# Kept-key selection in pairs of fp16 elements, each rank written twice

## The diff under test

`places` holds every rank twice, side by side, and the steps, the ranks and the result of the comparison are all read or written with an innermost pair of elements that lie next to each other. To write both copies, the multiplication that makes `places` is done twice. `keepT` and `places` move from buffers of their own to the unused end of the region that holds `picks`.

```diff
+        keepT = spare16[:, spare_at:spare_at + 2 * SEQ].rearrange("p (t r) -> p t r", t=TPB)
+        places = spare16[:, spare_at + 2 * SEQ:spare_at + 6 * SEQ].rearrange("p (b t h i) -> p b t h i", b=BATCH, t=TPB, i=2)
...
-            every_step = steps16[:].unsqueeze(1).broadcast_to([P, TPB * HEADS, KEEP])
+            step_pairs = steps16[:].rearrange("p (k i) -> p k i", i=2).unsqueeze(1).broadcast_to(
+                [P, TPB * HEADS, KEEP // 2, 2])
...
-                return picks[:, row % 3, :, :, :].rearrange("p t h k -> p (t h) k")
+                return picks[:, row % 3, :, :, :].rearrange("p t h (k i) -> p (t h) k i", i=2)
...
-                return places[:, row, :, :].rearrange("p t h -> p (t h)").unsqueeze(2).broadcast_to(
-                    [P, TPB * HEADS, KEEP])
+                return places[:, row, :, :, :].rearrange("p t h i -> p (t h) i").unsqueeze(2).broadcast_to(
+                    [P, TPB * HEADS, KEEP // 2, 2])
...
-                nc.vector.tensor_tensor(picks_of(row), every_step, places_of(row), ALU.is_equal).then_inc(s_picks, 1)
+                nc.vector.tensor_tensor(picks_of(row), step_pairs, places_of(row), ALU.is_equal).then_inc(s_picks, 1)
...
-                    nc.vector.tensor_tensor(places[:].rearrange("p b t h -> p t b h"),
-                                            PS[:, 1, :].rearrange("p (t b h) -> p t b h", t=TPB, h=HEADS),
-                                            keepT[:].rearrange("p t (b h) -> p t b h", h=HEADS), ALU.mult).then_inc(s_places, 1)
-                    dve.wait_ge(s_places, 1)
+                    for i in range(2):
+                        nc.vector.tensor_tensor(places[:, :, :, :, i].rearrange("p b t h -> p t b h"),
+                                                PS[:, 1, :].rearrange("p (t b h) -> p t b h", t=TPB, h=HEADS),
+                                                keepT.rearrange("p t (b h) -> p t b h", h=HEADS),
+                                                ALU.mult).then_inc(s_places, 1)
+                    dve.wait_ge(s_places, 2)
```

More of the change, by code:

```diff
@@ L96, in program @@
         keep = sb("keep", [P, 2, SEQ], F16)
-        keepT = sb("keepT", [P, TPB, 2 * P], F16)
         keepT_ps = PS[:, 0, 0:SEQ].bitcast(F16).rearrange("p (t r) -> p t r", t=TPB)
-        places = sb("places", [P, BATCH, TPB, HEADS], F16)
         steps16 = sb("steps16", [P, KEEP], F16)
@@ L133, in program @@
         picks = spare16[:, kv_size:kv_size + 3 * pick_size].rearrange("p (b t h k) -> p b t h k", b=3, t=TPB, h=HEADS)
+        spare_at = kv_size + 3 * pick_size
+        keepT = spare16[:, spare_at:spare_at + 2 * SEQ].rearrange("p (t r) -> p t r", t=TPB)
+        places = spare16[:, spare_at + 2 * SEQ:spare_at + 6 * SEQ].rearrange("p (b t h i) -> p b t h i", b=BATCH, t=TPB, i=2)
         rec = sb("rec", [P, HEADS, 2])
@@ L1247, in _ @@
                     act.wait_ge(s_keepT_ps, 1)
-                    nc.scalar.copy(keepT[:], keepT_ps).then_inc(s_keepT, 1)
+                    nc.scalar.copy(keepT, keepT_ps).then_inc(s_keepT, 1)
                     for c in steps:
```

## The program it belongs to

```python
k_keep = max(1, int(tgt_len * SPARSITY))
rs_t = jnp.transpose(routing_scores, (0, 2, 1))
_, top_idx = jax.lax.top_k(rs_t, k_keep)
keep = keep.at[..., top_idx].set(True)
sparse = jnp.where(keep[:, :, None, :], attn, NEG_INF)
w = jax.nn.softmax(sparse, axis=-1)
out = jnp.einsum('bhqk,bhkd->bhqd', w, v)
```

## Where the time went without the edit

| what | value |
|---|---|
| median of three runs | 1193.51 us |
| profiled execution, its own time | 1193.61 us |
| profiled execution, span | 1191.7 us |
| DVE busy, 150 to 200 us | 44.83 of 50 us |
| PE busy, 150 to 200 us | 42.12 of 50 us |
| ACT busy, 150 to 200 us | 32.16 of 50 us |
| granted clock, 90 to 110, 110 to 150, 150 to 200 us | 0.67, 0.91, 1.00 |

### Its profile

The page is one execution under the profiler, slowest core; times in us unless marked ns, Lnnn a source line. Parts: engine busy times, 40 slices in busy tenths (PEclk is TensorE's granted clock), DMA queues, the critical chain, the costliest instruction groups (busy, mean ns, idle before and its releaser), DMA issues. The chain is left out here.

```text
span 1191.7 us, 23877 instructions
## 1 busy us (share of the span) xinstructions
PE 1042.3 (87%) x8787; PEld 538.2 (45%) x8787; DVE 929.6 (78%) x2038; ACT 744.1 (62%) x1218; POOL 563.7 (47%) x689
## 2 busy tenths in 40 slices
PE   6938888887769999999995898998977999999998
PEld 4425555553634444444442344444443444444443
DVE  7677898985867788877884788888866777877775
ACT  3654666664146666566662888888874666666664
POOL 6741355532536766666661011112113667666664
PEclk9856999997689999999996899999998999999999
DMA  7000000000066444775430000000007755557761
GB/s 240 2 0 2 2 2 2 2 2 2 1 144 140 97 99 98 142 144 120 96 72 0 2 2 2 1 2 2 2 2 144 144 118 112 112 119 150 153 129 42
DMA packets 46116, 78.94 MB, mean 66 GB/s; under 512 B 4553, under 2 KB 11409, under 8 KB 45617
## 3 DMA queue, kind: packets, MB, share of 16 engines
q1 hardware_dynamic: 46000, 77.41, 30.8%
HBM read 74.26 MB, written 3.15 MB: 65 GB/s over the span
## 5 line engine op out<-in xcount | busy, mean ns | idle before, releaser
L1916 POOL TENSOR_TENSOR stacks<-hid,hid_hi 128x512 f16<-128x512 f32 x256 | 295.4, 1159 | 210.1 <-ACT hid_hi L1832 210.1
L1842 ACT ACTIVATE PS<-PS,m_bg 128x512 f32<-128x512 f32 x256 | 169.0, 660 | 162.2 <-PE PS L1770 161.8
L1873 DVE TENSOR_TENSOR probs<-PS,w_wide 128x512 f32<-128x512 f32 x256 | 176.0, 688 | 92.9 <-ACT PS L1842 91.8
L1878 DVE SCALAR_TENSOR_TENSOR hid<-PS,m_bu,probs 128x512 f32<-128x512 f32 x256 | 192.3, 751 | 9.0
L1614 DVE TENSOR_REDUCE mz<-PS 128x2 f16<-128x512 f32 x256 | 165.4, 691 | 34.5 <-PE PS L1365 31.8
L1832 ACT CAST hid_hi<-hid 128x512 f16<-128x512 f32 (+1 forms) x272 | 165.8, 610 | 26.5 <-DVE hid L1878 25.9
L1545 ACT ACTIVATE probs<-PS 128x1024 f32<-128x1024 f32 x128 | 131.5, 1027 | 26.1 <-PE PS L1357 25.5
L321 POOL TENSOR_TENSOR var_eps<-moments,epsilon 128x2 f32<-128x2 f32 (+1 forms) x88 | 17.6, 200 | 222.7 <-DVE moments L1649 191.0
L1768 PE MATMUL PS<-x_hi,wg_hi 128*128 128x512 f16 x272 | 104.0, 382 | 16.1 <-PEq L515 8.3
L1784 PE MATMUL PS<-hid_hi,wd_hi 128*128 128x512 f16 x256 | 97.2, 380 | 8.4 <-POOL stacks L1916 8.4
L1769 PE MATMUL PS<-x_lo,wg_hi 128*128 128x512 f16 x272 | 104.1, 383 | 0.0
(11 more groups left out here) (229 smaller groups left out, 2056.3 us busy)
## 6 DMA issues: line engine op xcount, KB each, us to landing
w_wide<-w_scratch SPq DMA_DIRECT2D x128, 512.0 KB, 12.2
out_dram<-X SPq DMA_DIRECT2D x8, 256.0 KB, 17.7
w_wide<-wg_dram SPq DMA_DIRECT2D x1, 1088.0 KB, 7.8
w_wide<-wu_dram SPq DMA_DIRECT2D x1, 1088.0 KB, 10.1
w_wide<-wd_dram SPq DMA_DIRECT2D x1, 1088.0 KB, 10.2
w_scratch<-wT SPq DMA_DIRECT2D x16, 64.0 KB, 1.6
X<-x_dram SPq DMA_DIRECT2D x1, 768.0 KB, 5.2
sel<-sel_dram SPq DMA_DIRECT2D x1, 512.0 KB, 3.8
```

The lines of the kernel that those rows point to most:

```text
L1842: nc.scalar.activation(gate_shared if k == 0 else gate, gate, ACT.Silu, bias=m_bg[0:m, e:e + 1], scale=1.0 / WS).then_inc(s_silu, 1)
L1873: nc.vector.tensor_tensor(gw[:, r, :], PS[:, (cp + k) % 2, :], w_wide[:, cp, k - 1, :], ALU.mult).then_inc(s_gw, 1)
L1878: nc.vector.scalar_tensor_tensor(hid[:, r, :], PS[:, 2 + (cp + k) % 2, :], m_bu[:, e:e + 1], gw[:, r, :], ALU.add, ALU.mult).then_inc(s_hi ...
L1916: nc.gpsimd.tensor_tensor(hid_lo[:, r, :], hid[:, r, :], hid_hi[:, r, :], ALU.subtract).then_inc(s_hlo, 1)
```

## On the chip

Change in run time: -1.2%.

The kernel after takes 1179.47 us (median of four runs, 1178.56 to 1180.22), the kernel before 1193.38 us over four runs (1192.3 to 1194.33): a ratio of 0.9883, 95% interval 0.9866 to 0.9901, 13.9 us less. The profiled execution of after has a span of 1177.9 us, 13.8 less than before.

What follows compares the result with a forecast made beforehand. The prediction put the comparison on the loop of the kept-key stage, with TensorE waiting for the sum behind it. 14 x 0.96 = 13.4 us plus 1.0 for the first comparison, 14.4 off 1193.5, gave 1179 us, range 1173 to 1184.

Steps and rivals of the forecast that it cites:

- forecast at 1.8 to 1.9 us: Kept-key stage, DVE: the comparison of 3264 elements falls from 3.55 us to 1.8 to 1.9, some 1.7 less.
- the rival in which pairs gain nothing and their short runs cost time: Comparisons: two-element runs add 0.3 us in each of 15, the ranks 0.7; 1198.7 us, chance of slower 0.02.
- only part of the 1.7 us would come out: Steady steps: the sum also waits for the last product with the old values, ending near 179.1 us; DVE idles.
- The gain of a steady step: Kept-key stage: each step shrinks by TensorE's wait for the sum of the values, 0.96 us; 14 give 13.4 us.
- Ahead of the steps the forecast had 1.0 us: First comparison, ahead of the pipeline: saves 1.7 us, loses 0.7 to writing the ranks a second time.
- 14.4 us: Whole kernel: total gain forecast, 13.4 us from 14 comparisons between full steps and 1.0 from the first, off 1193.5.
- later stages only move forward: After the kept-key stage: all later stages start earlier and otherwise stay the same, no size given.

## Review

### Why the prediction held, and where its terms were off

The main cause, outright: with the ranks written twice, every operand of the comparison is read or written in adjacent fp16 pairs, and this took it from 3549 to 1848 ns. TensorE had waited in each steady step for the sum of the gathered values, which DVE does right behind the comparison; it no longer waits, and the steady step fell from 11.91 to 10.86 us. With 1.45 us won before the first full steps and less than 1.05 in each of the early ones, the kernel after is 13.80 us ahead where the steps end, of 13.9 us in all. With the comparison alone put back to unpaired reading, ranks still written twice, it took 3.55 us and the undisturbed step 11.91 us again.

- The comparison was forecast at 1.8 to 1.9 us, by the difference between an fp16 and an fp32 operation on 512 elements. It took 1.85, and the rival in which pairs gain nothing and their short runs cost time is out. A paired comparison of 1632 elements took 1000 ns, so each further element costs 0.52 ns, where unpaired, with the same rank read again and again (a step of zero), 3264 elements took 3549 ns. The Trainium skill, page "VectorE: DVE Perf Modes", section "What auto-detection actually checks", has VectorE take its double-rate mode 2×_1P if every tensor is 16-bit with a step of one or minus one; the trace agrees (1848 ns in pairs, 3549 with the step of zero).
- That only part of the 1.7 us would come out was forecast: the step loses TensorE's wait, and DVE idles for the rest, since the sum must also wait until TensorE has multiplied the softmax with the old values in the same buffer. Halving the paired comparison to 1.00 us left the step at 10.85 us and raised DVE's idle time from 0.56 to 1.41 us, which shows that this product now holds the sum, and not the comparison.
- The gain of a steady step was forecast slightly low. The forecast took TensorE's mean wait over 14 rows, 0.96 us, for every step. A steady step, with a listed wait of 0.99, lost 1.05: without the wait TensorE also starts the next matmul 0.06 us before the modelled end of the one ahead. The first three full steps lost 0.64 to 0.85, where the waits ran from 0.37 to 1.43 us. The time that DVE has free was by the forecast's sum 1.7 - 0.96 = 0.74 us and is 0.65: a second comparison that delayed the first by 0.81 us lengthened the step by 0.17.
- Ahead of the steps the forecast had 1.0 us, the first comparison's 1.7 less 0.7 for the second writing of the ranks. The first sum of values came 1.19 us earlier: 1.08 by these two terms (the second writing cost 0.62), and 0.11 that were there before the comparison.
- The forecast left TensorE's clock out. In the profiled execution of the kernel after, one steady step with a granted clock of 0.79 in its first 8 us took 12.19 instead of 10.85 us; the kernel before had no such step. No run isolated the clock, and why it fell there is open.
- That 14.4 us came so close to 13.9 is in part luck. Against the forecast's 0.96 a step, ten steady steps gave 0.9 us more in all and the time before the first full step 0.45 more, the three early steps gave 0.7 less, and the step with the low clock 1.2 less. Without that step's 1.34 us the lead in the traces would be 15.1 us.
- The forecast that later stages only move forward held: the lead was 13.80 us at the end of the steps and 13.8 at the end of the program.

### What to carry to other kernels

When an operation on 16-bit data takes longer per element than others on 16-bit data (here 3549 ns for 3264 elements, against 411 for 512 and, once paired, 1848 for 3264), look for the one operand that is read at a step of zero; storing that operand twice and comparing in pairs cost 0.62 us once here and took 1.70 us off each of 16 operations. Price the gain not by the operation but by what waits behind it: the next releaser in line, here a product that is ready 1.05 us before the old comparison would end and 0.65 us after the new one, says how much comes out. A step of the pipeline without the operation can name that releaser before anything is built: in the late step that has no comparison, DVE idled 2.04 us for this product before the sum. It did not give the size: in a steady step with the paired comparison, idle time and comparison together were 0.56 + 1.85 = 2.41 us.

### What the runs showed of the hardware

POOL's normalisation of a row, two operations that read and write SBUF, runs through part of the comparison, and its time follows the comparison: on average 2180 ns each with a comparison of 3.55 us, 1320 with 1.85, 928 with 1.00 us, and 2104 with the comparison alone put back to 3.55 us. The median in the kernel before was 798 and the slowest took 3807. It was off the path here: the step stayed at 10.85 us when it fell from 1320 to 928. The Trainium skill, page "SBUF — State Buffer", section "Who interferes with whom", says that a DVE instruction with two SBUF inputs contends with a GpSimd instruction that reads SBUF; the trace agrees.

The POOL group of the kernel before, 100 to 270 us:

```profile
L1272 POOL TENSOR_SCALAR xn<-X,moments,rstd 128x128 f32<-128x128 f32 x24 | 52.2, 2180 | 8.3 <-PE PS L898 8.3
```

Groups of the kernel with half the comparison, 100 to 257 us, which show the POOL operation and the comparison side by side:

```profile
L1278 POOL TENSOR_SCALAR xn<-X,moments,rstd 128x128 f32<-128x128 f32 x24 | 22.1, 928 | 10.7 <-PE PS L899 10.7
...
L1149 DVE TENSOR_TENSOR w_wide<-steps,w_wide 128x1632 f16<-128x1632 f16 x13 | 13.0, 1000 | 0.0
```

The time of one core also went with TensorE's mean granted clock from run to run: the same kernel before took 1202.17 us at a mean of 0.919 and 1190.8 us at 0.944. A difference of less than a per cent is then better read from a step of the timeline at a granted clock of 1.00 than from totals.
